# Cross-attention with a binarized feed-forward on eight cores: two matmuls for the rope part and mask, later sums moved earlier, weight splits and weight rows moved

## The chip, the cores and the metric

The kernel runs on the 8 cores of one Trainium2 chip. Each core takes one batch element, and the weights are the same on all of them. The time is that of the slowest core, in microseconds (us).

## The reference

```python
# per core (batch element): x (224, 1024), ctx (750, 1024), itok (224,)
q = layernorm(x); kv_c = ctx @ W_kvc                      # kv_c (750, 256)
q_c = q @ W_dq                                            # (224, 384)
q_nope = q_c @ W_uq; q_rope = rope(q_c @ W_qr)            # 16 heads of 128, of 64
k_nope = kv_c @ W_uk; v = kv_c @ W_uv; k_rope = rope(kv_c @ W_kr)
scores = (q_nope . k_nope + q_rope . k_rope) / sqrt(192)
good = (k_ids <= itok) & (k_ids >= itok - 8)              # 9 keys of each query
x = x + (softmax(where(good, scores, -1e30)) @ v) @ W_o   # (224, 1024)
bw = sign(weight) * mean(abs(weight), axis=1)             # weight (1024, 1024)
x = x + layernorm(x) @ bw.T + bias
```

## The kernel before, in words

The kernel is written engine by engine: each engine has one program in a fixed order, and semaphores join them. A matmul operand is mostly a pair: a high part, rounded to the one-pass float type (fp32r), and a low part, the rest. A product is then three matmuls: high by high, high by low, low by high.

The stages, in order of time:

- **Key table.** For each of six blocks of 125 keys, the latent `kv_c` (PE, L1047), split, and the roped key part (PE L1034, DVE `row_rotate` L763, POOL L378), written to a table in HBM. Amid this, the first layer norm: means, differences, squares (ACT, L447, `norm_square`), their sum over the eight blocks (DVE L668, L670, L672, `norm_sqsum`) and the variance matmul (PE L1070) between the first and the second third of `x @ W_dq` (PE L1078).
- **Queries**, one pair of heads after the other, eight pairs. PE: L1115 (rope, then the two nope products), L990 to L992 (`absorb` of the pair before with `W_uk`), L1125 (the swap of rope halves). ACT: L524 (high part of the rope product), L515 (`rotated_high`, high part of the turned rope queries), L436 (high part of a weight unit), L535, L542. DVE: L843, L850, L824 and L826 (`rotate`), L741 (`window_slot`, one seventh of the mask), L833, L836, L811 (`rotated_low`). POOL: L357 (low part of a weight unit), L382 (gathers of key rows, one for each tile of 14 queries), L408 (`rotated_low` of the last pairs).
- **Attention**, 16 tiles of 14 queries. A tile is `keys_t` (L1094, L1097), `turn` (L1190), `score` (L1169 to L992 on `heads_split`), softmax by two tiles (DVE L869 to L883, ACT L551), `probs_t` (L1198), `weighted` (L990 to L992 on `probs_t`). `score` has ten matmuls of 224 columns: one for the mask, six for the latent part, three for the rope part (`three`, with the keys' rope half twice above itself in partitions, and each head's queries in one half of the partitions, zeros in the other).
- **Values** (`W_uv`, 8 units) and **output projection** (`W_o`, 32 units "wo", PE L1249 and L1250). A unit is 128x512 weights in one of eight slots of `w_raw`; SP loads it (L310) when the unit seven before it has been used, one engine makes `w_high`, one `w_low`. In `W_o` ACT (L436) makes the high parts of even units and DVE (L639) those of odd ones, POOL (L357) the low parts of even units and DVE (L642) those of odd ones. Between units DVE takes the signs of the feed-forward weights (L943, from the load `ff`, L337) and adds the first half of the output (L933), and ACT takes the row sums of their magnitudes (L580, `magnitude`, from the load `ffn`, L332). The 32 units run as 16 and 16, each half with 64 matmuls of L1249.
- **Tail**: second layer norm and the feed-forward (PE L1287).

SP is one queue in a fixed order: a wait there holds back all later loads.

## Time and profile before

| | |
|---|---|
| median of 3 runs | 236.05 us (232.83 to 239.36) |
| the profiled execution | 238.0 us, of which the span of its slowest core (core 2) 236.2 |
| spans of the cores | 219.5 to 236.2 us |
| busy, core 2 | PE 202.7, DVE 147.8, ACT 111.2, POOL 85.4 us |
| loads | 41.55 MB, mean 176 GB/s |

Busy time is the sum of an engine's instructions, the span runs from a core's first to its last instruction. A row of the profile gives a line of the kernel, an engine, what is written and read, and what ended the idle time before it. The granted clock of TensorE is 1.0 (2.4 GHz) or 0.5 (1.2 GHz), and a stretch shows their mean.

### The profile page before, as it was taken

Reading aid. Unit: us, or ns where it says so; the run is one execution under the profiler, and the core shown is the slowest. Engines: PE = TensorE matmul, PEld = TensorE weight load, DVE = VectorE, ACT = ScalarE, POOL = GpSimd, SP = SyncE. Lnnn points to the kernel's source line nnn. Section 1 sums busy time; section 2 is a strip of 40 time slices with the busy share of each in tenths; the row PEclk is TensorE's granted clock in tenths of the full one; section 3 lists DMA queues with packets and bytes.
Section 4 is the critical chain, followed back from the end, with each engine's and each line's share of the span. In section 5 each row is a group of like instructions: output and inputs, shape, how many; then the busy total and the mean of one; then the engine's idle time right before and its main releaser. Section 6 shows DMA issues by size and latency. Waiting matters only on the chain.

```text
span 236.2 us, 3835 instructions; the slowest of 8 cores (219.5 to 236.2 us)
## 1 busy us (share of the span) xinstructions
PE 202.7 (86%) x1312; PEld 187.2 (79%) x1312; DVE 147.8 (63%) x334; ACT 111.2 (47%) x271; POOL 85.4 (36%) x86
## 2 busy tenths in 40 slices
PE   0699998799899997899999965999969984697993
PEld 0588887699899997799899855999858874696993
DVE  0002784723876949357777896377348899935675
ACT  0222235401775647767888964364237433202460
POOL 9702111205565753599800000044225475100413
PEclk9999999799999999999999998599999999599998
DMA  5999933356898898350253340246999996000004
GB/s 106 293 301 338 338 123 106 113 161 170 265 289 274 288 290 288 106 163 3 92 178 97 99 154 11 86 138 167 311 314 309 333 345 226 0 0 0 3 3 155
DMA packets 20617, 41.55 MB, mean 176 GB/s; under 512 B 2456, under 2 KB 8327, under 8 KB 20598
## 3 DMA queue, kind: packets, MB, share of 16 engines
q1 hardware_dynamic: 16746, 33.23, 44.2%
q0 software_dynamic: 1280, 5.24, 7.6%
q10 hardware_dynamic: 2572, 2.83, 4.1%
q8 instruction: 11, 0.18, 0.3%
q14 instruction: 8, 0.07, 0.1%
HBM read 38.46 MB, written 2.84 MB: 175 GB/s over the span
## 4 chain that ended last, share of the span: by engine, by line
PE 49%; DVE 25%; DMA 14%; issue 5%; ACT 5%; POOL 1%; ACTq 0%; POOLq 0%; DVEq 0%
PE ps L1047 9%; PE ps L1115 8%; DMA w_raw<-in_wo 7%; PE ps L1249 6%; PE ps L1078 4%; DMA w_raw<-in_uk 4%; PE ps L990 4%; PE ps L992 3%; PE ps L991 3%; DMA split_f<-in_ctx 3%; DVE probs_t L889 3%; DVE split L895 3%; PE ps L1250 3%; PE ps L1287 2%; DVE split L943 1%
## 5 line engine op out<-in xcount | busy, mean ns | idle before, releaser
L357 POOL TENSOR_TENSOR w_low<-w_raw,w_high 128x512 fp32r<-128x512 f32 x32 | 43.1, 1349 | 84.5 <-ACT w_high L436 83.9
L1249 PE MATMUL ps<-heads_split,w_high 128*128 128x448 f32 x128 | 44.0, 396 | 8.3 <-DVE w_low L642 7.3
L1249 PEld LDWEIGHTS ps<-heads_split,w_high 128*128 128x128 f32 x128 | 25.1, 196 | 13.0 <-DVE w_low L642 8.1
L1250 PE MATMUL ps<-heads_split,w_low 128*128 128x224 f32 x128 | 34.8, 272 | 0.0
L1047 PE MATMUL ps<-split_f 128*125 128x256 f32 x96 | 25.9, 412 | 7.9 <-DMA split_f<-in_ctx 7.9
L436 ACT ACTIVATE w_high<-w_raw 128x512 fp32r<-128x512 f32 x24 | 15.1, 631 | 31.2 <-DMA w_raw<-in_wo 23.4
L1115 PE MATMUL ps<-parts,w_raw 128*128 128x224 f32 x144 | 28.6, 353 | 0.0
L1047 PEld LDWEIGHTS ps<-split_f 128*125 128x125 f32 x96 | 18.4, 204 | 10.6 <-DMA split_f<-in_ctx 7.9
L1115 PEld LDWEIGHTS ps<-parts,w_raw 128*128 128x128 f32 x144 | 26.6, 190 | 0.1
L1250 PEld LDWEIGHTS ps<-heads_split,w_low 128*128 128x128 f32 x128 | 25.6, 200 | 0.0
L639 DVE CAST w_high<-w_raw 128x512 fp32r<-128x512 f32 x16 | 13.5, 842 | 9.9 <-DMA w_raw<-in_wo 9.9
L382 POOL DMA_INDIRECT gathered_split<-key_table,idx x16 | 15.6, 974 | 3.9 <-issue 2.9
L1287 PE MATMUL ps<-gathered_split,split 128*128 128x224 f32 x128 | 15.1, 276 | 1.2 <-ACT gathered_split L443 1.0
L1287 PEld LDWEIGHTS ps<-gathered_split,split 128*128 128x128 f32 x128 | 14.6, 192 | 1.7 <-issue 1.3
L1176 PE MATMUL ps<-split,parts_split 128*128 128x224 f32 x96 | 14.7, 288 | 0.0
L378 POOL TENSOR_TENSOR gathered<-parts 125x64 f32<-125x64 f32 x12 | 4.8, 416 | 27.4 <-DVE parts L763 27.4
L642 DVE TENSOR_TENSOR w_low<-w_raw,w_high 128x512 fp32r<-128x512 f32 x16 | 14.1, 882 | 0.6
L773 DVE TENSOR_TENSOR gathered_split<-ps,gathered_split 125x256 fp32r<-125x256 f32 x6 | 2.5, 424 | 16.8 <-ACT gathered_split L478 16.8
L889 DVE TENSOR_TENSOR probs_t<-ps,probs_t 64x112 fp32r<-64x112 f32 x32 | 8.7, 271 | 6.4 <-ACT probs_t L570 6.0
L1176 PEld LDWEIGHTS ps<-split,parts_split 128*128 128x128 f32 x96 | 12.0, 192 | 0.2
L1078 PE MATMUL ps<-gathered,w_raw 128*128 128x224 f32 x48 | 11.4, 394 | 0.4 <-DVE parts L763 0.4
L990 PE MATMUL ps<-split,w_high 128*128 128x224 f32 x32 | 10.5, 327 | 1.4 <-DVE split L895 1.4
(163 smaller groups left out, 486.8 us busy)
## 6 DMA issues: line engine op xcount, KB each, us to landing
w_raw<-in_wo SPq DMA_DIRECT2D x32, 256.0 KB, 6.6
gathered<-in_ffn SPq DMA_DIRECT2D x8, 512.0 KB, 3.5
split_f<-in_ff SPq DMA_DIRECT2D x8, 512.0 KB, 7.9
w_raw<-in_uq SPq DMA_DIRECT2D x16, 192.0 KB, 5.1
split_f<-in_ctx SPq DMA_DIRECT2D x5, 500.0 KB, 12.4
w_raw<-in_uk SPq DMA_DIRECT2D x8, 256.0 KB, 4.3
w_raw<-in_uv SPq DMA_DIRECT2D x8, 256.0 KB, 5.9
w_raw<-in_dq SPq DMA_DIRECT2D x6, 256.0 KB, 13.6
```

The costliest lines, as they stand in the source:

```text
L357: pool.tensor_tensor(WLO[:, u % NW, 0:WIDTH[u]], WRAW[:, u % NW, 0:WIDTH[u]], WHI[:, u % NW, 0:WIDTH[u]].bitcast(f32), ALU.subtract).then_ ...
L382: pool.indirect_dma_start(out=G[:, t, :].bitcast(f32), out_offset=None, in_=table, in_offset=bass.IndirectOffsetOnAxis(ap=IDX[:, t:t + 1], ...
L436: act.activation(WHI[:, u % NW, 0:WIDTH[u]], WRAW[:, u % NW, 0:WIDTH[u]], ACT.Copy).then_inc(S["w_hi_act"], 1)
L889: ins = dve.tensor_tensor(PT[half, t % PTR, 1, :, g, :], PS[half, pt_bank(t), 0:ROWS_S].rearrange("p (h q) -> p h q", q=QG), PT[half, t % ...
L990: pe.matmul(out_, whi, xhi, start=first, stop=False)
L1047: last = pe.matmul(PS[0:CK, 6 + e, 0:KVC], CTX[:, c, CK * k:CK * (k + 1)], KVW[:, k, :], start=(k == 0), stop=(k == KD - 1))
L1078: last = pe.matmul(psn(qc_bank[m]), raw_tile(u, t % 4), CEN[:, k, :], start=(k == 0), stop=(k == KD - 1))
L1115: last = pe.matmul(dst, raw_tile(u, k), QCF[:, k, :], start=(k == 0), stop=(k == KC - 1))
L1176: pe.matmul(dst, KT[:, t % KTR, zk, w, :], queries, start=False, stop=False)
L1249: pe.matmul(out_, whi, x2, start=first, stop=False)
L1250: return pe.matmul(out_[:, 0:N], wlo, x2[:, 0:N], start=False, stop=final)
L1287: return pe.matmul(psn(ff_bank[m]), w, Y[:, k, z, :], start=(k == 0 and z == 0), stop=(k == KD - 1 and z == 1))
```

## The change

1. **Scores.** The rope part and the mask are two matmuls in place of four. `QR_A` has the high part of the rope queries in partitions 0 to 63 and the low part in 64 to 127; one matmul with the twice stacked high keys gives both products. `QR_B` has the high part in 0 to 63 and a one-hot of the query in 64 to 70; the tile `KL` has the low keys and the mask rows. The one-hot comes by a load at the start (100 KB, POOL's queue), and three clears on POOL go (L362 to L364). ACT now writes the high part twice, 64x448 each, where it wrote two of 64x224; DVE adds the rope halves in two instructions of 64x224 into a double-buffered tile `turned`, where it was one of 128x224, and subtracts in one of 64x448 where it was two of 64x224. POOL's share of that (L408) goes to DVE. The gathers of the last four tiles no longer wait for it, nor for the mask.
2. **Rows of the sign weights.** All eight loads of `ffn` (512 KB each) stand ahead of the first wo unit on SP; before, seven did, and the eighth stood behind wo 9. ACT takes their magnitudes in reverse order, one after each of the units wo 7 to wo 14, where it was one after every second unit.
3. **High parts of `W_o`** are all made by ACT; DVE keeps the low parts of odd units.
4. **Squares.** `norm_sqsum(0)` stands ahead of the last `row_rotate` on DVE.

```diff
-    HI_BY.append(None if kind_ in RAW else "pool" if kind_ == "uv" else "dve" if kind_ == "wo" and odd else "act")
+    HI_BY.append(None if kind_ in RAW else "pool" if kind_ == "uv" else "act")
     LO_BY.append(None if kind_ in RAW else "dve" if kind_ == "wo" and odd else "pool")
...
-        QR = R2R[:, :].rearrange("p (s g h q) -> p s g h q", s=2, g=NGRP, h=H)
+        QR_A, QR_B = (R2R[:, H * N * i:H * N * (i + 1)].rearrange("p (g h q) -> p g h q", g=NGRP, h=H) for i in range(2))
+        LOWER, UPPER, MASKED, K_B = slice(0, R), slice(R, 2 * R), slice(R, R + QG), slice(0, R + QG)
...
-                for m in range(KD):
-                    if u == FFR_FROM + (0 if m < FFR_SLOTS else NW + 2):
-                        if m < FFR_SLOTS:
-                            sp.wait_ge(S["pv_mm"], -(-(m + 1) * D // TW))
-                        else:
-                            sp.wait_ge(S["alpha_abs"], m - FFR_SLOTS + 1)
-                        sp.dma_start(FFR[:, m % FFR_SLOTS, :], ffn[:, D * m:D * (m + 1)]).then_inc(ffr_dma[m % FFR_SLOTS], 16)
+                if u == FFR_FROM:
+                    for m in range(KD):
+                        sp.wait_ge(S["pv_mm"], -(-(m + 1) * D // TW))
+                        sp.dma_start(FFR[:, m, :], ffn[:, D * m:D * (m + 1)]).then_inc(ff_dma[m], 16)
...
-            pool.memset(R2R[:, :].bitcast(f32), 0.0).then_inc(S["qr_clear"], 1)
-            pool.memset(MV[:, :], 0.0).then_inc(S["clear"], 1)
-            pool.memset(OH[:, :], 0.0).then_inc(S["clear"], 1)
+            pool.dma_start(R2R[MASKED, H * N:2 * H * N], hot.bitcast(f32r)).then_inc(hot_dma, 16)
...
             def rotated_high(q):
                 act.wait_ge(S["rope_sum"], q + 1)
-                for e in range(2):
-                    half = slice(R * e, R * (e + 1))
-                    ins = act.activation(QR[half, 0, :, 2 * q + e, :], TMP[half, 1, :].rearrange(grouped, q=QG), ACT.Copy)
-                ins.then_inc(S["qr_hi"], 1)
+                source = TURNED[LOWER, q % 2, :, :].rearrange("p e (g q) -> p g e q", q=QG)
+                act.activation(QR_A[LOWER, :, 2 * q:2 * q + 2, :], source, ACT.Copy).then_inc(S["qr_hi"], 1)
+                act.activation(QR_B[LOWER, :, 2 * q:2 * q + 2, :], source, ACT.Copy).then_inc(S["qr_b"], 1)
...
             for m in range(KD):
-                split(at("wo", NW - 1 + 2 * m))
-                magnitude(m)
+                split(at("wo", NW - 1 + m))
+                magnitude(KD - 1 - m)
             split(len(UNITS))
...
+            norm_sqsum(0)
             row_rotate(NC - 1)
-            norm_sqsum(0)
             norm_rstd(0)
...
-                dve.tensor_tensor(TMP[:, 1, :], TMP[:, 0, :], TMP[:, 1, :], ALU.add).then_inc(S["rope_sum"], 1)
+                if p >= 2:
+                    dve.wait_ge(S["qr_b"], p - 1)
+                    dve.wait_ge(S["qr_lo"], p - 1)
+                for e in range(2):
+                    half = slice(R * e, R * (e + 1))
+                    ins = dve.tensor_tensor(TURNED[LOWER, p % 2, e, :], TMP[half, 0, :], TMP[half, 1, :], ALU.add)
+                ins.then_inc(S["rope_sum"], 1)
...
-                if 0 <= q < PAIRS - 2:
+                if 0 <= q < PAIRS - 1:
                     rotated_low(q)
...
                 dst = PS[:, 2, 0:GPT * ROWS_S]
-                pe.matmul(dst, MV[:, 128 * t:128 * (t + 1)], OH[:, :], start=True, stop=False)
...
-                rotated = [QR[:, z, GPT * t:GPT * (t + 1), :, :].rearrange("p g h q -> p (g h q)") for z in range(2)]
-                last = three(dst, KT[:, t % KTR, 0, 0, :], KT[:, t % KTR, 1, 0, :], *rotated, False, True)
+                rotated, masked = (z[rows, GPT * t:GPT * (t + 1), :, :].rearrange("p g h q -> p (g h q)")
+                                   for z, rows in ((QR_A, slice(0, 2 * R)), (QR_B, K_B)))
+                pe.matmul(dst, KT[:, t % KTR, 0, 0, :], rotated, start=False, stop=False)
+                last = pe.matmul(dst, KL[K_B, t, :], masked, start=False, stop=True)
```

How the order moves, at three places. In each row stand the line, the operation and what is written and read.

DVE at the end of the key table, before: `parts<-ps,consts` is `row_rotate`, the three rows on `gathered` and `tmp` are `norm_sqsum`.

```order
38 L763 TENSOR_TENSOR parts<-ps,consts 125x64 x2
39 L773 TENSOR_TENSOR gathered_split<-ps,gathered_split 125x256
40 L763 TENSOR_TENSOR parts<-ps,consts 125x64 x2
41 L668 TENSOR_TENSOR gathered<-gathered 128x896
42 L670 TENSOR_TENSOR gathered<-gathered 128x448
43 L672 TENSOR_TENSOR tmp<-gathered 128x224
```

And after:

```order
38 L742 TENSOR_TENSOR parts<-ps,consts 125x64 x2
39 L752 TENSOR_TENSOR gathered_split<-ps,gathered_split 125x256
40 L649 TENSOR_TENSOR gathered<-gathered 128x896
41 L651 TENSOR_TENSOR gathered<-gathered 128x448
42 L653 TENSOR_TENSOR tmp<-gathered 128x224
43 L742 TENSOR_TENSOR parts<-ps,consts 125x64 x2
```

The three sums pass the last two products of `row_rotate`.

DVE over one pair of the query stage, before: `turned` does not exist, `mask` is the mask tile.

```order
60 L843 TENSOR_TENSOR parts_split<-ps,parts_split 128x448
61 L850 TENSOR_TENSOR split<-ps,split 128x64x7 x2
62 L824 TENSOR_TENSOR tmp<-ps,consts 128x224
63 L826 TENSOR_TENSOR tmp<-tmp 128x224
64 L741 TENSOR_TENSOR mask<-window,block_mask 7x32x9
65 L833 TENSOR_TENSOR parts_split<-ps,parts_split 128x224
66 L836 TENSOR_TENSOR tmp<-ps,consts 128x224
67 L811 TENSOR_TENSOR heads_split<-tmp,heads_split 64x32x7 x2
```

And after:

```order
60 L818 TENSOR_TENSOR parts_split<-ps,parts_split 128x448
61 L825 TENSOR_TENSOR split<-ps,split 128x64x7 x2
62 L793 TENSOR_TENSOR tmp<-ps,consts 128x224
63 L800 TENSOR_TENSOR turned<-tmp 64x224 x2
64 L721 TENSOR_TENSOR rope_low_mask<-window,block_mask 7x32x9
65 L808 TENSOR_TENSOR parts_split<-ps,parts_split 128x224
66 L811 TENSOR_TENSOR tmp<-ps,consts 128x224
67 L787 TENSOR_TENSOR heads_split<-turned,heads_split 64x32x14
```

One sum has become two, two subtractions have become one of twice the length.

DVE about the middle of the wo units, before: `x_sb<-x_sb,ps` adds the first half of the output, `split<-split_f` takes signs.

```order
223 L639 CAST w_high<-w_raw 128x512
224 L642 TENSOR_TENSOR w_low<-w_raw,w_high 128x512
225 L943 TENSOR_SCALAR split<-split_f 128x1024
226 L639 CAST w_high<-w_raw 128x512
227 L642 TENSOR_TENSOR w_low<-w_raw,w_high 128x512
228 L933 TENSOR_TENSOR x_sb<-x_sb,ps 128x896 x2
229 L954 TENSOR_TENSOR gathered<-x_sb 128x448
230 L943 TENSOR_SCALAR split<-split_f 128x1024
231 L639 CAST w_high<-w_raw 128x512
232 L642 TENSOR_TENSOR w_low<-w_raw,w_high 128x512
```

And after:

```order
209 L623 TENSOR_TENSOR w_low<-w_raw,w_high 128x512 x2
210 L918 TENSOR_SCALAR split<-split_f 128x1024
211 L623 TENSOR_TENSOR w_low<-w_raw,w_high 128x512
212 L908 TENSOR_TENSOR x_sb<-x_sb,ps 128x896 x2
213 L930 TENSOR_TENSOR gathered<-x_sb 128x448
214 L918 TENSOR_SCALAR split<-split_f 128x1024
215 L623 TENSOR_TENSOR w_low<-w_raw,w_high 128x512 x2
```

Every cast is gone from DVE; the rest keeps its order.

## Rows read from the trace of the kernel before

**Rows 1.** Spans and mean granted clock of two of the cores.
```profile
core 2: 236.2 us, clock 0.960
core 6: 231.7 us, clock 0.956
```

**Rows 2.** Busy time by stretch, core 2, all engines; then clock, DMA share, GB/s.
```profile
43.20:46.60 3.40, 3.40 (x10) 3.08 (x10) 2.19 (x3) 2.53 (x5) 0.00 (x0) 0.50 0.28 82
```

**Rows 3.** The same of core 6, at the end of attention.
```profile
140.60:154.30 13.70, 11.27 (x51) 10.69 (x52) 6.66 (x17) 4.77 (x12) 0.00 (x0) 0.50 0.18 59
```

**Rows 4.** Timeline, core 2, 34 to 43 us: start, duration, engine; idle before in brackets.
```profile
34.49 1.70 ACT L447 ACTIVATE gathered<-gathered 128x1792 f32<-128x1792 f32 x1 [0.39 <-issue]
...
40.44 0.36 DVE L763 TENSOR_TENSOR parts<-ps,consts 125x64 f32<-125x64 f32 x2 [3.01 <-PE ps L1034]
...
40.79 0.28 PE L1014 MATMUL ps<-gathered_split,one_r 125*1 125x256 f32 x1
...
42.49 0.39 DVE L672 TENSOR_TENSOR tmp<-gathered 128x224 f32<-128x224 f32 x1
42.98 0.84 PE L1070 MATMUL ps<-tmp,consts 128*128 128x224 f32 x2 [1.92 <-DVE tmp L672]
```

**Rows 5.** The chain that ended last, core 2, two pairs of the query stage.
```profile
65.91 3.41 PE ps L1115 x18
70.88 3.41 PE ps L1115 x18
```

**Rows 6.** Timeline, core 0, one round of the query stage, DVE and ACT.
```profile
64.27 0.62 DVE L843 TENSOR_TENSOR parts_split<-ps,parts_split 128x448 fp32r<-128x448 f32 x1 [1.16 <-ACT parts_split L535]
...
66.29 0.39 DVE L826 TENSOR_TENSOR tmp<-tmp 128x224 f32<-128x224 f32 x1
...
66.72 0.83 ACT L515 ACTIVATE heads_split<-tmp 64x224 fp32r<-64x224 f32 x2 [1.32 <-DVE tmp L826]
...
68.67 0.62 DVE L843 TENSOR_TENSOR parts_split<-ps,parts_split 128x448 fp32r<-128x448 f32 x1 [0.29 <-ACT parts_split L535]
```

**Rows 7.** The same, one round later: ACT before the weight unit.
```profile
72.96 0.63 ACT L436 ACTIVATE w_high<-w_raw 128x512 fp32r<-128x512 f32 x1 [1.02 <-DMA w_raw<-in_uk]
```

**Rows 8.** Timeline, core 2, 59 to 62 us, POOL beside DVE.
```profile
59.46 1.26 POOL L357 TENSOR_TENSOR w_low<-w_raw,w_high 128x512 fp32r<-128x512 f32 x1 [1.94 <-ACT w_high L436]
...
60.36 1.01 DVE L811 TENSOR_TENSOR heads_split<-tmp,heads_split 64x224 fp32r<-64x224 f32 x2
```

**Rows 9.** The chain that ended last, core 2, two tiles: start, us, what.
```profile
98.43 0.10 PE ps L1169
...
100.49 0.10 PE ps L1169
```

**Rows 10.** The chain in the stretch 112 to 146 us, core 2: its shares by line.
```profile
by line: DVE split L895 19.1%; DVE probs_t L889 18.0%; issue 15.6%; DVE parts L883 6.2%; ACT probs_t L570 6.1%; DVE stat L879 5.2%; DVE parts L871 5.1%; DVE stat L869 4.3%; DVE parts_split L803 4.0%; DVE stat L881 2.8%; PE ps L1176 2.0%; PE
```

**Rows 11.** L1249 alone, core 2: both halves of the wo units.
```profile
160.30:184.20 23.90, 20.96 (x64) 11.97 (x65) 1.00 0.91 281
184.20:213.70 29.50, 23.09 (x65) 13.08 (x64) 0.88 0.48 166
```

**Rows 12.** The same of core 6, second half.
```profile
186.85:209.20 22.35, 20.95 (x65) 11.91 (x64) 1.00 0.61 213
```

**Rows 13.** The same of core 0, first half.
```profile
153.60:174.10 20.50, 20.30 (x64) 12.01 (x64) 1.00 0.95 325
```

**Rows 14.** The chain that ended last, core 2, 193 to 203 us.
```profile
193.12 1.66 DVE w_low L642
...
197.47 1.76 DVE split L943
199.23 1.41 DVE w_high L639
```

**Rows 15.** Timeline, core 2, ACT amid the wo units.
```profile
188.05 0.63 ACT L436 ACTIVATE w_high<-w_raw 128x512 fp32r<-128x512 f32 x1 [1.68 <-DMA w_raw<-in_wo]
...
189.69 0.63 ACT L436 ACTIVATE w_high<-w_raw 128x512 fp32r<-128x512 f32 x1
```

More of the change, by code:

```diff
@@ L260, in program @@
         ff_dma = [sem(f"ff_dma{i}") for i in range(FF_LOADS)]
[L261 removed]
         names = (
[L263 removed]
+            "pt_clear idx_seg idx_mm idx_chain idx_ready mask_ready perm_ready "
             "tab_mm row_full row_hi row_lo row_t_mm row_t rope_mm row_rt row_rope mean_mm mean_hi mean_lo mean_clear "
```

94 lines of the change are left out of this document (35 added, 59 removed).

## The prediction

> **What bounds the kernel now.** The time is that of the slowest core, so I read the spans first: core 2 ends at 236.2, core 6 at 231.7, both with a mean granted clock near 0.96 [rows 1]. TensorE then had 1.2 GHz for 231.7 x 0.044 / 0.5 = 20 us on core 6; 13.7 of these lie together at the end of attention [rows 3], and core 2 has 3.4 of them from 43.2 us on [rows 2]. A core loses half of such a stretch where TensorE paces it. Next the chain of waits and the timelines, stage by stage; four places bear on the change.
>
> The squares: TensorE ends its key work at 41.07, then stands still for 1.92 us until DVE's last sum of squares is there [rows 4], and on core 2 the clock falls at once [rows 2]. The queries: TensorE has a pair every 4.97 us [rows 5]; beside it runs a round over DVE and ACT, L843, L850, L824, L826, L515, L436, L535 and back, which takes 68.67 - 64.27 = 4.40 us where no load is late [rows 6] and is held up in the next pair, where ACT stood 1.02 us for a weight unit [rows 7]. Attention: a tile takes 100.49 - 98.43 = 2.06 us while only scores run [rows 9]; from tile 5 on, the chain is DVE and ACT, and the scores' L1176 has 2.0% of it [rows 10]. The wo units: 16 of them take 20.5 us where nothing waits, 1.28 a unit [rows 13]; core 2 needs 23.9 for the first half, with the DMA engines 91% busy, and 29.5 for the second, at 48% [rows 11]. So the first half waits for loads and the second for something else: DVE, which goes from a low part over the output sum and the signs to the next cast and low part without a stop [rows 14].
>
> **The change part by part.**
>
> *Squares first.* DVE stood idle from 40.44 - 3.01 = 37.43 on, and ACT had the squares at 34.49 + 1.70 = 36.19 [rows 4]. The three sums take 42.49 + 0.39 - 40.71, about 2.1 us (they start when L763, at 40.44, is through), so they are done by 39.6. TensorE then needs only L763, ready at 40.80, before its own 41.07 [rows 4]. The whole 1.92 us goes. With no stop there I expect no fall of the clock there either: 3.4 us at half clock gave half the work [rows 2], so 1.7 more on the cores that had it, 0 on others. I take **-3.6** for cores 2 and 6 (core 6 has 6.7 us at half clock outside its long stretch, and I count half of that here), bounds -1.9 and -3.6.
>
> *Queries.* DVE's L826 becomes two instructions; the one of 0.39 is the nearest row, so +0.39 a pair [rows 6], bounds 0 and +0.39. ACT's two copies of 224 columns took 0.83 together [rows 6]; a copy of 512 took 0.63 [rows 15], so one of 448 is about 0.415 + 224 x (0.63 - 0.415) / 288 = 0.58 and two are 1.16: +0.33, bounds 0 and +0.83 (twice as long). Both lie in the round: 4.40 + 0.39 + 0.33 = **5.12 us against TensorE's 4.97**. It now hides under nothing and gives nothing back when a load is late. Over the six pairs that it repeats in, 0.15 each is 0.9 us; part of it is slack that exists, part of a late load's delay now stays. The two subtractions in one save DVE at most 0.4 beside the path. L408 comes to DVE at the last pair, ahead of its L843, and pushes the last `absorb` by up to one such instruction, 0.6; against it POOL's step after the last copy goes. I take **+0.9** for the whole, bounds 0 and +2.5 (the same 5.12 with ACT's copies at twice their length is 5.6, 0.65 x 4 pairs).
>
> *Scores.* Ten matmuls become eight. L1169 stands for 0.10 in the chain [rows 9], and a rope matmul of the same 224 columns is taken alike: 0.21 a tile. Where TensorE and ACT alternate, tiles 1 to 5 and the last one or two, this counts: **-1.35** for six and a half tiles. From tile 5 on it lies beside the DVE round of [rows 10] and counts nothing. Bounds 0 and -3.4 (16 tiles). The three clears on POOL that go and the one-hot's 100 KB that comes at the start are beside the key table's own work: 0, and 0.3 at most if that load holds up the first one. The four late gathers start earlier and are needed some 30 us later: 0.
>
> *High parts to ACT, rows whole before.* The second half of wo: without casts, DVE's stretch from 193.12 to the low part after the cast at 199.23 loses that 1.41 and the contention of its neighbours, yet the output sum and a sign row still stand in it [rows 14]. If DVE has finished its earlier low parts in time, TensorE runs at 1.28 a unit, 20.5; if not, the same block of low part, two sums, signs, low part (1.66, then 2.7 from 194.78 to 197.47, 1.76, and 1.66 again, less what DVE is ahead) leaves up to 2 or 3 us. I take 22.5 for core 2, so **-7.0**, half of its 7 us at half clock (29.5 x 0.12 / 0.5) included [rows 11]; bounds -9.0 and -3. Core 6 already has 22.35 [rows 12]: **-0.35**. The first half: 0.5 MB of loads goes to a time with free DMA engines, which at 281 GB/s is -1.9 us [rows 11]. But ACT now has a copy and a magnitude for each of eight units in a row, and such a pair takes 189.69 - 188.05 = 1.64 us [rows 15] where TensorE takes 1.28: 8 x 0.36 = +2.9 if nothing hides it. I take **0**, bounds -1.9 and +2.9. The wait on SP for a magnitude also goes, with the load behind it.
>
> DVE's two L811 took 1.01 beside POOL's L357 [rows 8], where two instructions of L826's length would be 0.78 [rows 6]. The Trainium skill, page "SBUF — State Buffer", section "Who interferes with whom", says that a DVE instruction with two SBUF inputs waits out a GpSimd instruction that reads SBUF. L826 is such an instruction and is doubled; by that rule the query round would be longer still, and it makes the second rival below. The sum above doesn't use it.
>
> **The sum.** Core 2: 236.2 - 3.6 + 0.9 - 1.35 - 7.0 + 0 = 225.2. Core 6: 231.7 - 3.6 + 0.9 - 1.35 - 0.35 + 0 = 227.3. So core 6 sets the time: 227.3 + 1.8 outside its span is 229.1, against 238.0 of the profiled execution, a ratio of 0.963. That execution was 2 us above the median of 236.05; the same ratio gives 227.3, and I say **227.5**.
>
> **The rivals.**
>
> 1. *ACT becomes the bound of the first wo half.* For it: it stands at 1.64 against 1.28 for eight units. Against it: the loads arrive no faster than 23.9 / 16 = 1.49 us a unit on core 2 anyway. Price: +2.9, so 230.5. Chance 0.12.
> 2. *The query round runs into POOL.* Each L826 half that meets POOL's L357 of 1.26 waits up to 0.9 longer; the round is then 6.0 and the queries cost +1.0 for seven pairs, 7 us in place of 0.9. For it: L811 did lengthen by 0.23 for the two [rows 8]. Against it: L357 follows L436, and L826 comes a round later. 227.5 + 6 = 233.5, within 2% of before. Chance 0.10.
> 3. *The second wo half is bound by loads after all* and DVE only filled the wait: then core 2 keeps 27 us there, gains 2.5 instead of 7 and ends at 229.7, which with 1.8 and the same ratio is a time of 229.6. Against it: 48% DMA there. Chance 0.12.
> 4. *The clock falls more often in attention, and the kernel is slower.* TensorE has a fifth less work in each score, and the clock fell on core 6 at the end of this stage for 13.7 us, in which TensorE was busy for 11.27 [rows 3]; at half clock a tile's TensorE work of some 2 us (2.06 in [rows 9]) becomes 4, longer than the DVE round. A half-clock stretch costs up to half its length, so the gain of 9 us is gone once one core has some 18 us more of it in attention and the values; with 26 us more it is 227.5 + 13 = 240.5. Against it: it needs nearly the whole stage, and core 2 had the full clock through attention with the same DVE-bound rounds. Chance 0.06.
> 5. *The change doesn't do what it says:* TensorE's stop at 41 us moves to another wait (L763 or the row sums), and the fall of the clock with it. Then 3.6 stays: 231. Against it: 0.27 us between L763's 40.80 and 41.07. Chance 0.05.
>
> **How the numbers follow.** The forecast has 0.55, with its own range of 222 to 231: the bounds above, taken together in part. Rivals 1, 3 and 5 lie inside or at the edge of it, rival 2 at 233.5. The range of 8 in 10 is 221.5 to 234.5; it leaves out rival 4, and the forecast's own ends. A measurement of this kernel can tell about 2% from no change, 231.3 and 240.8. Faster by over 2%: the forecast, rivals 1 and 3 with most of their chance, 0.74. Within 2%: rival 2, half of rival 5 and the slow ends, 0.19. Slower: rival 4 and what I don't see, 0.07.
>
> **What would show it.** In the trace of the changed kernel: the variance matmul follows the key work without a stop, and no half clock from 43 us on; pairs of queries at 4.97 to 5.15, and DVE or ACT in the chain there; tiles at 1.85 before the first softmax and as long as before after it; no cast on DVE, and second wo halves of 20.5 to 23 on all cores; ACT's copy and magnitude back to back in the first. The forecast fails if pairs come at 5.4 or more, if the second half keeps a stop of 3 us or more amid it, or if the slowest core has over 20 us at half clock again.

## The result, and the profile of the changed kernel

The changed kernel took **232.71 us** in the median of its runs (232.44 to 234.65) against 235.64 (232.83 to 239.36) for the kernel before: ratio **0.987**, 95% interval 0.982 to 0.992. Measured a second time, with the kernel before beside it, it gave 0.975 (0.966 to 0.985, the run `changed_again` below). I had forecast 227.5, a ratio of 0.963. The time lies in the range of 221.5 to 234.5, but the change is worth a third to two thirds of what I had said.

The profiled execution took 232.93 us, 231.1 of them on cores 3 and 4. In the view of the cores, three of which stand here, five of the eight clocks are below 0.956, the lowest of before [rows 1]:
```profile
core 2: 220.0 us, clock 0.984
core 3: 231.1 us, clock 0.941
core 4: 231.1 us, clock 0.948
```
Core 4 stands for the others from here on. First the squares, in its timeline (start, duration, engine, idle before in brackets), to be laid beside [rows 4]:
```profile
38.37 1.24 DVE L649 TENSOR_TENSOR gathered<-gathered 128x896 f32<-128x896 f32 x1
...
40.30 0.39 DVE L653 TENSOR_TENSOR tmp<-gathered 128x224 f32<-128x224 f32 x1
41.60 0.36 DVE L742 TENSOR_TENSOR parts<-ps,consts 125x64 f32<-125x64 f32 x2 [0.91 <-PE ps L1010]
...
41.95 0.28 PE L990 MATMUL ps<-gathered_split,one_r 125*1 125x256 f32 x1
42.07 0.30 PEld L1046 LDWEIGHTS ps<-tmp,consts 128*128 128x128 f32 x2
42.10 0.62 PE L1046 MATMUL ps<-tmp,consts 128*128 128x224 f32 x2
```
The last sum ends at 40.69, and the variance matmul L1046 follows the key work without a stop; before, TensorE stood for 1.92 us there. No core falls to half clock at 43 us, where four did.

Then the passage from the last pair of queries to the first scores, which the forecast had priced at nearly nothing:
```profile
91.57 1.10 DVE L800 TENSOR_TENSOR turned<-tmp 64x224 f32<-64x224 f32 x2
91.58 0.84 POOL L349 CAST w_high<-w_raw 128x512 fp32r<-128x512 f32 x1
...
92.70 0.28 DVE L782 TENSOR_TENSOR rope_low_mask<-ps,parts_split 64x128 fp32r<-64x128 f32 x1
...
92.91 1.67 DVE L825 TENSOR_TENSOR split<-ps,split 128x448 fp32r<-128x448 f32 x3
...
93.09 0.30 PE L1070 MATMUL ps<-consts,gathered_split 128*128 128x128 f32 x1 [0.66 <-issue]
...
94.45 1.27 POOL L352 TENSOR_TENSOR w_low<-w_raw,w_high 128x512 fp32r<-128x512 f32 x1
94.61 1.59 DVE L787 TENSOR_TENSOR heads_split<-turned,heads_split 64x448 fp32r<-64x448 f32 x1
...
95.66 1.01 POOL L349 CAST w_high<-w_raw 128x512 fp32r<-128x512 f32 x1
...
96.26 0.55 PE L1157 MATMUL ps<-heads_split,parts_split 128*128 128x224 f32 x1 [1.14 <-DVE heads_split L787]
```
L787, DVE's last low query part, reads two inputs in SBUF and runs beside POOL's subtraction L352, which reads SBUF too. It takes 1.59 us; the same instruction amid the query stage takes 0.62. It ends 0.48 us after POOL's subtraction, and TensorE's rope matmul waits 1.14 us for it. L825, whose first input is in PSUM, takes 0.61 us an instruction whether such POOL work runs beside it (72 executions on the eight cores) or not (56). The two L800 above, with both inputs in SBUF, take 1.10 together where the kernel before had one of 0.39 [rows 6]; behind them stands the small DVE subtraction L782, which ends at 92.98, just before TensorE goes on with L1070 after a stop of 0.66. POOL is there because its waits for `mask_ready` and for its own two lows went with L408: gathers and the splits of the value units (the high and low parts of the `W_uv` weights) begin some 7 us earlier on this core. In the windows of all engines (busy us, count; granted clock, DMA share, GB/s last) one sees what follows:
```profile
90.80:95.60 4.80, 3.24 (x23) 2.74 (x23) 4.69 (x9) 3.33 (x8) 4.64 (x5) 1.00 0.98 357
95.60:102.40 6.80, 6.14 (x30) 6.14 (x30) 2.13 (x6) 2.56 (x8) 6.55 (x8) 0.50 0.04 16
140.00:153.70 13.70, 11.27 (x53) 10.69 (x52) 6.64 (x16) 4.68 (x12) 0.00 (x0) 0.50 0.29 92
```
TensorE works 3.24 of 4.80 us, stops three times in that, the last time for L787, and then has 1.2 GHz for 6.8 us. **All eight cores have a fall between 90 and 98 us; none had one in the kernel before.** But L787 is not the whole of it. TensorE waits about 1.1 us for it on cores 1, 2, 4 and 7, 0.49 on core 6 and at most 0.12 on the other three. Seven cores stand 0.62 to 1.35 us ahead of L1070 as well. And on cores 3, 5 and 6 the first fall comes before either of the two, behind a stop of 0.96 to 1.87 us at the swap matmul L1101, for DVE's L811. Core 5:
```profile
88.41 0.45 PE L1101 MATMUL ps<-parts_split,perm 128*128 128x224 f32 x2 [1.87 <-DVE tmp L811]
```
```profile
90.40:100.60 10.20, 9.58 (x46) 9.13 (x46) 5.45 (x11) 5.51 (x14) 9.77 (x11) 0.50 0.37 105
```
The kernel before stops there too, for 0.71 to 1.36 us on six cores, and without a fall; its core 2:
```profile
91.90 0.45 PE L1125 MATMUL ps<-parts_split,perm 128*128 128x224 f32 x2 [1.36 <-DVE tmp L836]
```
In the chain of core 4, two tiles at half clock are 2.86 us apart (before at full clock 2.06 [rows 9]):
```profile
98.21 1.25 PE ps L1150 x6
...
101.07 1.26 PE ps L1150 x6
```
Five cores also have the long stretch of 13.7 us at the end of attention, where one had it before [rows 3].

The query pairs come no slower than before, 67.36 - 62.39 = 4.97 us [rows 5], and ACT's two copies take 0.60 each where I had said 0.58:
```profile
60.96 0.61 ACT L496 ACTIVATE heads_split<-turned 64x448 fp32r<-64x448 f32 x1 [1.61 <-DVE turned L800]
...
62.39 0.39 PE L1101 MATMUL ps<-parts_split,perm 128*128 128x224 f32 x2
...
67.36 0.39 PE L1101 MATMUL ps<-parts_split,perm 128*128 128x224 f32 x2
```
ACT's copy and magnitude stand back to back in the first wo half, as I had said, 169.51 - 167.93 = 1.58 us the pair, and cost nothing there:
```profile
167.93 0.63 ACT L418 ACTIVATE w_high<-w_raw 128x512 fp32r<-128x512 f32 x1 [0.27 <-DMA w_raw<-in_wo]
168.47 1.04 ACT L561 ACTIVATE gathered<-gathered 128x1024 f32<-128x1024 f32 x1
...
169.51 0.61 ACT L418 ACTIVATE w_high<-w_raw 128x512 fp32r<-128x512 f32 x1
```
In the second half the chain still goes through DVE's sums and signs to one low part, on cores 3, 4, 5 and 7 with a stop of TensorE of 2.4 to 3.1 us (compare [rows 14]):
```profile
192.73 1.10 DVE x_sb L908
...
193.85 0.63 DVE gathered L930
194.48 1.70 DVE split L918
196.18 1.68 DVE w_low L623
```

The stages, each from TensorE's first instruction in it to its first in the next, means over the eight cores of one profiled execution, in us. "Squares" is from the first matmul of `x @ W_dq` to the variance matmul, "first keys" from the first transpose of keys to the first score, "scores" ends at the first value matmul. The cores of one kernel differ by some 1.2 us in the queries (one standard deviation), so a mean there is good to about 0.5.

| kernel | squares | queries | first keys | scores | wo, first | wo, second |
|---|---|---|---|---|---|---|
| before | 6.1 | 40.4 | 2.9 | 51.4 | 22.8 | 24.8 |
| changed | 4.1 | 41.4 | 4.4 | 52.6 | 21.3 | 23.8 |
| changed_again | 4.1 | 41.6 | 4.4 | 51.4 | 21.0 | 22.6 |
| squares_only | 4.1 | 40.6 | 3.1 | 51.8 | 23.8 | 25.1 |
| wo_only | 6.1 | 40.3 | 3.0 | 51.6 | 21.1 | 22.5 |
| scores_only | 6.1 | 41.3 | 4.4 | 51.7 | 23.4 | 26.4 |
| scores_held | 6.1 | 40.7 | 3.6 | 50.5 | 22.3 | 25.7 |
| pool_held | 4.1 | 41.8 | 3.8 | 50.7 | 21.2 | 22.6 |
| held_and_low | 4.1 | 40.3 | 3.8 | 50.6 | 21.2 | 21.3 |
| without_and_low | 4.1 | 40.9 | 3.1 | 51.4 | 21.2 | 21.7 |

Queries, first keys and scores together are 94.7 us before, 98.4 and 97.4 in the changed kernel, 97.4 in scores_only, and 94.7 to 96.3 in the three of the table whose splits are held (scores_held, pool_held, held_and_low).

In the runs of splits_held, spare_work, low_first and keys_first, told below, cores 0 to 3 had a lower clock for long stretches, as in the kernel before beside them, so these four have no ratio and only cores 4 to 7, which were mostly undisturbed, are compared; such a group of four cores is left out of the other means too, and pool_beside has no ratio because one of its six runs is 1.5% or more below the other five.

### The profile page after: what moved, and what is told of

The parts are those of the page before. It is cut to its first block, busy times and chain, and to the rows that moved or that the text cites. A ratio compares the mean times of both kernels' runs of the same rounds, so it can differ in the third digit from the quotient of the medians.

```text
span 231.1 us, 3759 instructions; the slowest of 8 cores (220.0 to 231.1 us)
## 1 busy us (share of the span) xinstructions
PE 201.1 (87%) x1280; PEld 186.9 (81%) x1280; DVE 139.9 (61%) x320; ACT 121.2 (52%) x287; POOL 75.2 (33%) x81
## 4 chain that ended last, share of the span: by engine, by line
PE 50%; DVE 27%; DMA 11%; issue 5%; ACT 5%; POOL 1%; ACTq 0%
PE ps L1023 9%; PE ps L1226 8%; PE ps L1091 6%; DMA w_raw<-in_uk 4%; PE ps L1054 4%; PE ps L1227 4%; PE ps L966 4%; DMA w_raw<-in_wo 3%; DMA split_f<-in_ctx 3%; PE ps L968 3%; PE ps L967 3%; DVE probs_t L864 3%; DVE split L870 3%; PE ps L1264 2%; DVE split L825 2%
## 5 line engine op out<-in xcount | busy, mean ns | idle before, releaser
L352 POOL TENSOR_TENSOR w_low<-w_raw,w_high 128x512 fp32r<-128x512 f32 x32 | 42.8, 1337 | 90.0 <-ACT w_high L418 89.2
L1226 PE MATMUL ps<-heads_split,w_high 128*128 128x448 f32 x128 | 43.2, 391 | 3.3 <-DVE w_low L623 2.4
L1227 PE MATMUL ps<-heads_split,w_low 128*128 128x224 f32 x128 | 34.7, 271 | 0.0
L418 ACT ACTIVATE w_high<-w_raw 128x512 fp32r<-128x512 f32 x40 | 25.1, 628 | 18.1 <-DMA w_raw<-in_wo 12.6
L1226 PEld LDWEIGHTS ps<-heads_split,w_high 128*128 128x128 f32 x128 | 24.8, 194 | 7.1 <-DVE w_low L623 3.1
L1227 PEld LDWEIGHTS ps<-heads_split,w_low 128*128 128x128 f32 x128 | 25.2, 197 | 0.0
L623 DVE TENSOR_TENSOR w_low<-w_raw,w_high 128x512 fp32r<-128x512 f32 x16 | 14.6, 915 | 17.0 <-ACT w_high L418 16.6
L1150 PE MATMUL ps<-split,parts_split 128*128 128x224 f32 x96 | 16.1, 306 | 0.4 <-DVE split L825 0.4
L1264 PE MATMUL ps<-gathered_split,split 128*128 128x224 f32 x128 | 15.1, 277 | 1.2 <-ACT gathered_split L425 1.0
L371 POOL TENSOR_TENSOR gathered<-parts 125x64 f32<-125x64 f32 x12 | 3.6, 318 | 35.4 <-DVE parts L742 35.4
L1150 PEld LDWEIGHTS ps<-split,parts_split 128*128 128x128 f32 x96 | 13.5, 211 | 0.5 <-DVE split L825 0.5
L966 PE MATMUL ps<-probs_t,gathered_split 128*128 128x224 f32 x32 | 10.7, 335 | 1.8 <-DVE probs_t L864 1.8
L1073 PE MATMUL ps<-ident_r,gathered_split 128*128 128x128 f32 x64 | 11.2, 301 | 0.0
## 6 DMA issues: line engine op xcount, KB each, us to landing
w_raw<-in_dq SPq DMA_DIRECT2D x6, 256.0 KB, 13.3
```

The source lines that it names most:

```text
L352: pool.tensor_tensor(WLO[:, u % NW, 0:WIDTH[u]], WRAW[:, u % NW, 0:WIDTH[u]], WHI[:, u % NW, 0:WIDTH[u]].bitcast(f32), ALU.subtract).then_ ...
L418: act.activation(WHI[:, u % NW, 0:WIDTH[u]], WRAW[:, u % NW, 0:WIDTH[u]], ACT.Copy).then_inc(S["w_hi_act"], 1)
L623: dve.tensor_tensor(WLO[:, u % NW, 0:WIDTH[u]], WRAW[:, u % NW, 0:WIDTH[u]], WHI[:, u % NW, 0:WIDTH[u]].bitcast(f32), ALU.subtract).then_i ...
L966: pe.matmul(out_, whi, xhi, start=first, stop=False)
L1150: pe.matmul(dst, KT[:, t % KTR, zk, w, :], queries, start=(zk == zq == 0 and w == 1), stop=False)
L1226: pe.matmul(out_, whi, x2, start=first, stop=False)
```

## The experiments

The time is that of the slowest of eight cores, which hides much. So beside the ratio I give two means over all cores of all runs: the span, and the time at half clock, 2 x (1 - mean granted clock) x span. Their standard error is 0.3 to 0.6 us for the span, and the kernel before differs by 0.8 us between chips, so of two kernels on different chips less than about 1 us is not told apart. "Falls" counts the cores of the profiled execution with half clock between 86 and 104 us, of cores 4 to 7 alone where it names four; for splits_held it can't be counted.

| kernel | median us | ratio (95%) | mean core | half clock | falls |
|---|---|---|---|---|---|
| before, measured five times | 235.2 to 236.4; 242.4 beside splits_held, spare_work, low_first and keys_first | 1 | 228.9 to 229.7 | 11.3 to 13.0 | 0 of 8 |
| changed | 232.71 | 0.987 (0.982 to 0.992) | 226.2 | 17.2 | 8 of 8 |
| changed_again | 233.19 | 0.975 (0.966 to 0.985) | 224.9 | 15.1 | 7 of 8 |
| squares_only | 232.78 | 0.979 (0.971 to 0.987) | 226.6 | 10.8 | 2 of 8 |
| wo_only | 232.24 | 0.974 (0.966 to 0.982) | 225.2 | 10.0 | 0 of 8 |
| scores_only | 240.76 | **1.022** (1.015 to 1.028) | 233.6 | 21.1 | 8 of 8 |
| scores_held | 237.32 | 1.006 (1.001 to 1.011) | 230.6 | 15.6 | 1 of 8 |
| pool_held | 230.96 | 0.971 (0.963 to 0.980) | 223.3 | 8.3 | 3 of 8 |
| splits_held | 238.53 | none | 222.3 | 8.3 | - |
| pool_beside | 232.94 | none | 224.8 | 13.6 | 7 of 8 |
| spare_work | 239.57 | none | 226.6 | 13.3 | 4 of 4 |
| spare_held | 229.84 | 0.974 (0.967 to 0.981) | 224.0 | 8.9 | 5 of 8 |
| low_first | 238.25 | none | 223.7 | 9.4 | 2 of 4 |
| keys_first | 238.04 | none | 224.7 | 12.2 | 4 of 4 |
| held_and_low | 228.20 | 0.970 (0.962 to 0.978) | 221.9 | 9.7 | 1 of 8 |
| second_copy_late | 227.65 | 0.966 (0.958 to 0.975) | 221.4 | 9.1 | 3 of 8 |
| without_scores | 229.03 | 0.963 (0.950 to 0.976) | 221.8 | 8.0 | 0 of 8 |
| without_and_low | **226.41** | **0.961** (0.954 to 0.968) | 220.6 | 6.1 | 1 of 8 |

**One part at a time.** Three kernels, each the kernel before with one part of the change.

squares_only:
```diff
-            row_rotate(NC - 1)
             norm_sqsum(0)
+            row_rotate(NC - 1)
             norm_rstd(0)
```


> The kernel before with only the squares summed ahead of the last row rotation. Theory A (the squares gain what was forecast, and the scores' part gives it back between 90 and 100 us): the stop of 1.92 us before the variance matmul is gone on all cores, no core falls to half clock at 43 us, none falls at 90 to 97 us either (none did in the kernel before), and the time is 232 to 233.5, ratio 0.985 to 0.99. Rival (a fall of the clock is only put off: whoever does not have it at 43 us has it a stage later): half clock at 90 to 100 us on some cores, time 235 or more.

wo_only, the edits of `HI_BY`, of the loads of FFR and of `magnitude`:
```diff
-    HI_BY.append(None if kind_ in RAW else "pool" if kind_ == "uv" else "dve" if kind_ == "wo" and odd else "act")
+    HI_BY.append(None if kind_ in RAW else "pool" if kind_ == "uv" else "act")
...
-                split(at("wo", NW - 1 + 2 * m))
-                magnitude(m)
+                split(at("wo", NW - 1 + m))
+                magnitude(KD - 1 - m)
```


> The kernel before with only the sign weight's rows loaded whole and every high part of wo on ACT. Forecast's term: nothing in the first half of the wo units, 4 to 7 us less in the second on the cores that needed 26 to 29 (cores 2 to 5), 0.35 on the others: ratio 0.975 to 0.985. Theory C (DVE still goes from the output sum over the signs to its low part): the stop amid the second half is 2.4 to 3.1 us instead of up to 8 and a fall of the clock follows it on half of the cores; mean of the second half 24 us against 24.8, ratio 0.985 to 0.995.

scores_only, all the rest of the change, and nothing of these two.

> The kernel before with only the scores' part: rope and mask in two matmuls, and POOL's two lows and the one-hot gone. Theory A+B: half clock at 90 to 97 us on most cores, 13.7 us of it at the end of attention on at least three, first score to values 52 to 53 us instead of 51.4, queries about 1 us longer: this part alone is slower, ratio 1.00 to 1.02. Rival (the three parts meet: the early queries, not the scores' part, cause the fall): ratio 0.99 to 1.00, half clock at 90 us on at most two cores.

The squares gave 2.1% and the wo part 2.6%, each with 0.8 either way. The mean core says 2.6 and 4.0 us, between the forecast's bounds of 1.9 and 3.6 for the squares, and between its 0.35 and 7.0 on two cores for the wo part. The first half of the wo units gained 1.7 us in wo_only, where nothing was expected, and with squares_only two cores fall at 88 and 95 us after all, where none was expected. The scores' part made the kernel **2.2% slower** (1.5 to 2.8), 4.4 us on the mean core, with 9 us more at half clock. The three ratios multiply to 0.979 x 0.974 x 1.022 = 0.975, inside the interval of the second measurement of the whole and below that of the first.

**Is it POOL beside DVE?** pool_held adds one wait to the changed kernel, ahead of the last gathers; splits_held has it behind them; scores_held is scores_only with that of splits_held.
```diff
+            pool.wait_ge(S["qr_lo"], PAIRS)
             for t in range(G_EARLY, NT):
                 gather(t)
```


> The changed kernel with one wait more: POOL does not start the last gathers and the splits of the value units until DVE has made the last low query part. Theory A: that subtraction takes 0.62 us again instead of 1.59, the stop of 1.1 us before the first score's rope matmul goes, and with it the fall of the clock at 90 to 97 us on most cores: ratio to the kernel before 0.97 to 0.98 (changed kernel: 0.987). Rival (the fall comes of TensorE's having less work in the first tiles, not of this stop): the stop goes but the half clock stays on six cores or more, ratio 0.985 to 0.99.

> The changed kernel with POOL's last gathers early, as the change has them, and only the splits of the value units held until DVE has made the last low query part. Theory (DVE's subtraction with two inputs in SBUF waits beside POOL's subtraction, which reads SBUF too): as with everything held, L787's last one back at 0.62 us, half clock at 90 to 97 us on at most four cores, ratio 0.968 to 0.976. Rival (it was the gathers' own time or their transfers): as the changed kernel, ratio 0.983 to 0.992, half clock there on seven or eight cores.

> The kernel before with only the scores' part, and the value units' splits on POOL held until the last low query part is made. If the meeting of POOL and DVE is the whole loss of the scores' part (1.022 alone): ratio 0.990 to 1.000, half clock per core 12 to 14 us instead of 21. Rival (the longer round of a query pair and the later first keys cost the rest): ratio 1.005 to 1.012, queries still 1 us longer than before.

Core 4 of pool_held in the timeline:
```profile
98.25 0.62 DVE L788 TENSOR_TENSOR heads_split<-turned,heads_split 64x448 fp32r<-64x448 f32 x1
...
98.92 0.37 PE L1158 MATMUL ps<-heads_split,parts_split 128*128 128x224 f32 x1 [0.17 <-DVE heads_split L788]
...
99.14 0.96 POOL L375 DMA_INDIRECT gathered_split<-key_table,idx  x1 [9.66 <-DVE heads_split L788]
```
One more wait, and the kernel is faster: the subtraction is back at 0.62 on all cores and TensorE's wait for it at 0.17 or less, the stops ahead of the keys' transpose are gone before the first score, half clock falls from 17.2 and 15.1 us to 8.3, the mean core by 1.6 to 2.9 us. By the ratio alone, 0.971 lies clear of the first measurement of the changed kernel and inside the interval of the second. splits_held does the same with early gathers (222.3 us, 8.3), and in scores_held, which also has early gathers, one core of eight falls; so it is the splits that matter, not the gathers or their transfers.

It is not all, though. The falls that pool_held keeps, on cores 1, 3 and 4 at 91.0, 89.7 and 94.0 us, each stand behind a stop of 1.03 to 1.87 us at the swap matmul. Over the undisturbed cores of all profiled executions, a fall in the stretch came on 3 of 40 with the old scores, 34 of 36 with the new scores and POOL beside DVE (pool_beside, told next, among them), and 19 of 48 with the new scores and the splits held. In the scores' part alone the wait takes the ratio from 1.022 to 1.006 and the mean core from 4.4 us above the kernel before beside it to 1.7 (230.6 against 228.9). So the meeting is some two thirds of that loss. Of the rest, the first keys keep 0.7 us (3.6 against 2.9); the remainder stays open, and the kernel is still not faster than before.

pool_beside turns it round. POOL waits as in pool_held, but starts one spare subtraction of 512 columns with DVE's last low part:
```diff
+            pool.wait_ge(S["qr_hi"], PAIRS)
+            pool.wait_ge(S["mask_ready"], 1)
+            spare = X[:, :, :].rearrange("p k n -> p (k n)")
+            pool.tensor_tensor(GF[:, G_EARLY * TW:G_EARLY * TW + 512], spare[:, 0:512], spare[:, 512:1024], ALU.subtract).then_inc(S["spare"], 1)
+            pool.wait_ge(S["spare"], 1)
+            pool.wait_ge(S["qr_lo"], PAIRS)
```


> POOL's gathers and splits are held as before, but one spare subtraction of 512 columns, both inputs in SBUF and its result read by nobody, is started on POOL by the same event as DVE's last low query part. Theory (the two engines' SBUF reads exclude each other, and the stop that this makes drops the clock): L787's last one takes 1.5 us or more instead of 0.62 on most cores, a stop of about 1 us ahead of the first rope matmul of the scores, half clock at 90 to 100 us on five cores or more, ratio 0.976 to 0.985. Rival (contention is real but one stop more doesn't drop the clock): the stop appears and the half clock there stays at three cores or fewer, ratio 0.971 to 0.975.

Core 2 of it in the timeline, then core 3's window behind its stop:
```profile
96.27 1.27 POOL L397 TENSOR_TENSOR gathered<-x_sb 128x512 f32<-128x512 f32 x1 [8.15 <-ACT heads_split L502]
96.39 1.63 DVE L793 TENSOR_TENSOR heads_split<-turned,heads_split 64x448 fp32r<-64x448 f32 x1
...
98.08 0.37 PE L1163 MATMUL ps<-heads_split,parts_split 128*128 128x224 f32 x1 [0.91 <-DVE heads_split L793]
```
```profile
93.10:99.90 6.80, 6.76 (x33) 6.76 (x34) 1.60 (x5) 2.80 (x9) 5.16 (x6) 0.50 0.54 160
```
One POOL instruction whose result nobody reads brings back the longer subtraction (1.03 to 1.63 us on the eight cores), the stop, falls on seven cores and 5 us of half clock. Its median is 0.990 of the one before on that chip, against 0.979 and 0.977 for pool_held and spare_held and 0.988 and 0.991 for the changed kernel. The stop was 0.6 us on seven cores, less than the 1 us expected, since DVE came to its part only after L831. On core 2 the fall, at 93.3, stood ahead of it, behind a stop of 1.87 at the swap, and on core 5, at 101.0, 9 us behind it, after another stop. The other five falls begin 0.6 to 2.0 us after the start of the stop. Taken away and put back, the meeting takes many of the falls with it and brings them back.

**Or TensorE's smaller work?** That was the prediction's rival 4. spare_work is the changed kernel, spare_held pool_held, with two matmuls more ahead of every score:
```diff
+                for _ in range(2):
+                    pe.matmul(PS[:, 2, GPT * ROWS_S:2 * GPT * ROWS_S], KT[:, t % KTR, 0, 1, :],
+                              QL[:, 0, 0, GPT * t:GPT * (t + 1), :, :].rearrange("p g h q -> p (g h q)"), start=True, stop=True)
```


> The changed kernel with two spare matmuls of 224 columns ahead of every score, into columns of the same bank that nobody reads: TensorE has ten matmuls a score again, all else is as changed. Theory A (a stop at the first score, made by DVE beside POOL, drops the clock): the fall at 90 to 97 us stays on six cores or more, half clock per core stays at 15 us or more, ratio 0.985 to 0.995. Rival 4 of the prediction (the fall comes of TensorE's smaller work): at most two cores fall there, half clock per core is back at 12 us or less, ratio 0.975 to 0.983.

> The kernel with POOL held, and the two spare matmuls ahead of every score. If the long stretch of half clock at the end of attention (13.7 us, two cores of eight with POOL held) comes of TensorE's smaller work: none is left, but each of the first tiles takes 0.2 us more, and the ratio is the same or up to 0.01 worse than with POOL held alone (0.971). Rival (it comes of the stops alone): still one to three cores of eight, ratio 0.975 to 0.982.

With TensorE's old amount of work and the stop left in, all four undisturbed cores still fall at 91 to 97 us: the fall there does not come of the smaller work. Half clock per core is 13.3 us, under the 15 I had set for theory A. With POOL held the spare work changes half clock little (8.9 against 8.3), though five cores fall in the stretch against three, four of the five behind stops of 1.58 to 1.87 at the swap; and the long stretch at the end of attention is there on two cores of eight in both. Over the undisturbed cores of all profiled executions that long stretch came on 10 of 40 with the old scores, 11 of 28 with the new and early splits, 2 of 8 in pool_beside and 16 of 48 with the new and held splits; what makes it is not settled.

**The order on DVE.** low_first is pool_held, held_and_low is splits_held, without_and_low is without_scores (squares and wo part, the scores as before), each with two low parts ahead of the sums and signs; keys_first is pool_held with the first keys' low part ahead of the last rotation; second_copy_late is held_and_low with ACT's copy into `QR_B` behind its two copies into `QL`.
```diff
-                    split(at("wo", H + 7))
-                    if v and unit - 3 <= H + 7:
+                    first = v and unit - 3 <= H + 7
+                    split(at("wo", H + 9 if first else unit))
+                    if first:
...
-                split(at("wo", unit))
+                split(at("wo", min(unit + (3 if unit > H + 7 else 0), 2 * H - 1)))
                 signs(v)
```
```diff
                     if h and p == PAIRS - 1:
-                        rotate(p)
                         keys_low(0)
+                        rotate(p)
```


> As the kernel with POOL held, and on DVE the low parts of units 25 and 27 stand ahead of the sums and signs that held them up. Theory C (the stop amid the second half of the wo units is DVE's order: output sums, sum of X, signs, then the low part of unit 25): the stop of 2.2 to 2.6 us goes on all cores, the second half takes 20.5 to 22.5 us (22.6 on the mean with POOL held), half clock amid it goes, ratio 0.960 to 0.968 against 0.971. Rival (the loads bind there, the stop moves to them): ratio unchanged, 0.970 or more.

> Gathers early, splits held, and the low parts of units 25 and 27 ahead of the sums and signs on DVE. Theory A and C together: no half clock at 90 to 97 us on most cores, stops of under 1 us in the second half of the wo units and no fall of the clock there, second half 21 to 22.5 us: ratio 0.960 to 0.970, the fastest of all. Rival (the order in the second half gives nothing, as the loads bind): 0.970 to 0.976.

> The kernel before with the squares summed first and the sign rows and high parts as changed, and the scores, rope parts and mask as before. If the parts add: ratio 0.979 x 0.974 = 0.954, the mean core 6 to 7 us under the kernel before, half clock per core 8 to 10 us, and so faster than the whole change (0.975 to 0.987). Rival (the scores' part helps beside the two others and only hurts alone): ratio 0.965 to 0.975, no faster than the changed kernel with POOL held (0.971).

> The same, with the low parts of units 25 and 27 ahead of the sums and signs on DVE. Theory C: 0.5 to 1.5 us less than the one without it on the mean core (it was 0.5 us beside the kernel that also holds its splits), ratio 0.948 to 0.953. Rival (the loads bind the second half by then): no difference.

> As the kernel with POOL held, and on DVE the low part of the first keys stands ahead of the last rotation. If the stretch from the first key transposes to the first score (3.7 us on the mean with POOL held, 2.9 in the kernel before) is set by DVE's order there: it is back at 3.0 to 3.2 us, ratio 0.967 to 0.969. Rival (the last low query part then comes later by as much and the first score waits for that): ratio 0.970 to 0.973, a stop ahead of the first rope matmul of the scores.

> The kernel with splits held and low parts first (0.970), and ACT's second copy of the turned queries moved from the middle of its round to the end. If the 0.6 us of that copy is what a query pair lacks (the step of the prediction that gave +0.9 us): stops ahead of the swap matmuls shrink, queries take 40 to 40.5 us instead of 41, ratio 0.963 to 0.968. Rival (DVE sets the round, not ACT): queries unchanged, ratio 0.968 to 0.973.

The chain of pool_held's core 2, then the wo matmuls L1227 of that core in the second half, and those of held_and_low's core 4 (L1228):
```profile
188.32 1.10 DVE x_sb L909
...
189.44 0.62 DVE gathered L931
190.07 1.70 DVE split L919
191.76 1.69 DVE w_low L624
```
```profile
178.40:202.50 24.10, 20.81 (x64) 11.96 (x64) 1.00 0.63 207
```
```profile
180.20:201.50 21.30, 20.61 (x65) 11.89 (x64) 1.00 0.65 214
```
With the low parts first no core of low_first or held_and_low has a stop over 0.9 us or a fall amid that half, and it takes 20.8 to 22.5 us on the cores of held_and_low, 21.3 on the mean. So the forecast's 20.5 to 23 was within reach, and DVE's order kept it away, not the loads. The mean gains less than that suggests: low_first has 22.3 us there, against 22.5 in pool_held. In time it is worth little or nothing: of the pairs that differ in this alone, low_first has 0.4 us more than pool_held on the mean core, held_and_low 0.4 less than splits_held, without_and_low 1.2 less than without_scores, and only the last pair was measured on one chip, at about twice its standard error.

without_scores gave 0.963, where 0.954 was expected if the parts add; its interval, 0.950 to 0.976, holds both that and part of the rival's range. It is no slower than any kernel with the new scores and held splits, and with the low parts first 220.6 us stand against 221.9 and 221.4: nothing here shows a gain in time from the scores' part. keys_first shortened the first keys only to 3.5 us and had falls on four cores of four, three of them from 100 us on, behind a stop of 1.85 to 2.02 us ahead of a transpose of the scores (L1168); what that stop comes of stays open. second_copy_late has the queries at 41.5 us, against 40.3 in held_and_low, which it was made from, so nothing shows that ACT's copy is what they lack; its ratio can't be told from held_and_low's.

## Why the prediction was wrong, step by step

- *Squares:* right. The stop of 1.92 us and the fall at 43 us are gone; -3.6 forecast, -2.0 on each core and -3.7 where the fall was, 2.1% in time.
- *Queries:* right in size, wrong in place. Pairs amid the stage keep 4.97 us, and the stage takes 41.4 and 41.6 against 40.4, so +1.0 to +1.2 where I had +0.9; on the mean of the 12 undisturbed executions with the new scores it is 41.2, of the 5 with the old 40.3. It is lost in the last pairs, not in a longer pitch. Part of it is in stops ahead of the swap matmuls: all of them in the stage come to 1.9 and 2.2 us a core in the changed kernel, 1.5 before, the longest 1.88 against 1.67. That such stops are followed by falls of the clock was no part of the term.
- *Scores:* the step that failed. "this counts: **-1.35** for six and a half tiles", and "The four late gathers start earlier and are needed some 30 us later: 0." The tile does become shorter, 1.84 us at full clock in pool_held's core 6 against 2.05 in core 0 before:
```profile
95.09 0.32 PE L1168 MATMUL ps<-consts,parts 128*112 128x128 f32 x1
96.93 0.32 PE L1168 MATMUL ps<-consts,parts 128*112 128x128 f32 x1
```
```profile
96.40 0.32 PE L1190 MATMUL ps<-consts,parts 128*112 128x128 f32 x1
98.45 0.32 PE L1190 MATMUL ps<-consts,parts 128*112 128x128 f32 x1
```
  The stage took 50.5 to 50.7 us in the three kernels of the table with held splits, 0.7 to 0.9 under before, though 51.7 in low_first and 54.2 in keys_first. In the changed kernel itself it took 52.6 and 51.4. So the term was over-sized, too. But of POOL I had moved only the gathers. Behind them in its queue stand eight casts and eight subtractions for the value units, and these came to lie beside DVE's last turned parts: the wait between POOL and DVE that the sum put at nothing. The first keys take 1.5 us more (0.6 of them go with the splits held), a score waits up to 1.14 us for L787, and the clock falls on every core, on five of the eight only behind stops that DVE makes here. In place of -0.45 us for queries and scores together, the part alone took 4.4 us more on the mean core and 2.2% in time, of which the splits held give back 2.7 us. What the held kernel still loses, 1.7 us, stays open but for the 0.7 at the first keys.
- *Rival 2* named the mechanism, gave it 0.10 and looked for it in the wrong place. Amid the query stage it is cheap; the meeting that cost is the last one. Of L787's 64 executions 40 overlap a POOL cast or subtraction by over 0.05 us; the last of each core are among them and take 1.26 us on the mean, up to 1.59, the 32 others 0.69; the 24 that don't overlap take 0.62 each. The Trainium skill, page "SBUF — State Buffer", section "Who interferes with whom", has it that a DVE instruction with two SBUF inputs contends with a GpSimd instruction that reads SBUF, and that the shared port pair is an exclusive lock. These rows agree, L825 with one input in PSUM included, which stays at 0.61, and I had left it out of the sum.
- *Rival 4*, a clock that falls more often, came true in part (15 to 17 us of half clock against 11 to 13), by another road than the smaller work it rested on. That the slowest core "has over 20 us at half clock again" was one of my three signs of failure: core 4 has 6.8 + 13.7 + 3.4 = 23.9.
- *The slowest core:* luck. Core 6 ended at 227.2 us where I had 227.3. It had its long stretch of 13.7 us again, as the sum took for granted, and two falls near 90 and 98 us that the sum did not have. But four other cores had the long stretch as well, and cores 3 and 4, at 226.9 and 230.0 before, set the time with 231.1. In changed_again core 6 had 224.1 and core 5 was the slowest, with 231.0: one execution does not tell which core is slow in the next.
- *Wo part:* right in sum. Forecast for all but the queries and scores: 231.7 - 3.6 - 0.35 + 1.8 = 229.55 on core 6, 0.9645 of 238.0; without_scores gave 0.963, with an interval wide enough for a per cent either way. The first half gained 1.5 us, within its bounds, rivals 1 and 3 did not occur (ACT's pairs cost nothing, and held_and_low shows that loads don't bind the second half). A stop of DVE's making stayed there, of "up to 2 or 3 us", as allowed for; "second wo halves of 20.5 to 23 on all cores" held on four of the eight, the others took 25.3 to 26.9, and the 3.1 us on core 5 is over the 3 us that I had named as a sign of failure.

## What to carry to other kernels

When a change takes a wait away, follow the whole queue behind it, not its first instructions: everything there starts earlier, and it matters what it then runs beside. An engine's early work that nobody needs yet can be worth a wait of its own, above all POOL's, where DVE's two-input instructions are just then waited for by TensorE. And a stop of one microsecond may cost more than one: look at what the clock does behind it. Here a stop was followed by a fall on some cores and not on others, so count cores and executions, not one row.

## What the runs showed of the hardware

- DVE and POOL: in the changed kernel, where they overlap a POOL cast or subtraction by over 0.05 us, DVE's L623 (two SBUF inputs) took 1.23 us on the mean of 51, up to 1.78, and 0.69 in each of 77 others; the signs L918 (one SBUF input) up to 1.81 against 0.69. POOL pays as well: L349 took up to 1.01 instead of 0.61.
- On core 4 of the changed kernel TensorE's clock fell to 1.2 GHz though TensorE was busy for 3.24 of the 4.80 us before and never stood for more than 1.14 at a time (of which 0.48 had passed when the clock fell), and in the half-clock stretches it was busy for 6.14 of 6.80 and 11.27 of 13.70 us.
- A stop of this size alone does not decide it: with stops of 1.36 us at the swap the kernel before kept 2.4 GHz on cores 2 and 4, and core 2 of changed_again kept it through stops of 0.95, 0.66 and 1.13.
- The 9 us more of half clock in scores_only stand against 4.4 us more on the mean core, about half, as the prediction took it; some of the 4.4 are the stops themselves.
